# One quarter of a projection taken from the unfolded picture, the other quarters whole, and build's copies shared four and four

**Profile.** How to read it: one execution, slowest core, us unless ns; L and a number is a source line. 1 busy time by engine, 2 the same in 40 slices (tenths; PEclk the granted TensorE clock), 3 DMA queues, 4 the chain that set the end, 5 groups by cost and what they waited for, 6 DMA issues and landing times.

```text
span 116.7 us, 4761 instructions
## 1 busy us (share of the span) xinstructions
PE 97.8 (84%) x2202; PEld 71.2 (61%) x2202; DVE 48.7 (42%) x129; ACT 39.9 (34%) x104; POOL 12.0 (10%) x8
## 2 busy tenths in 40 slices
PE   7958999799999999999999977888999798726310
PEld 7823749543479857555579966877889543215310
DVE  0000458694793208577820000000001498475991
ACT  0500206647579031230430200120301139987800
POOL 8995000000000000000000000000000000402000
PEclk9999999999999999999999999999999999995555
DMA  3999999960008999910005664340000000000486
GB/s 100 357 373 393 419 443 427 362 267 3 3 8 278 439 408 442 401 72 0 6 0 124 191 189 119 100 115 0 6 6 6 6 0 0 0 0 0 180 306 234
DMA packets 6259, 19.77 MB, mean 170 GB/s; under 512 B 704, under 2 KB 1760, under 8 KB 5216
## 3 DMA queue, kind: packets, MB, share of 16 engines
q1 hardware_dynamic: 5472, 18.27, 42.2%
q10 hardware_dynamic: 768, 1.20, 2.9%
HBM read 17.38 MB, written 2.10 MB: 167 GB/s over the span
## 4 chain that ended last, share of the span: by engine, by line
PE 59%; DVE 17%; DMA 7%; ACT 6%; issue 5%; SPq 1%; POOL 1%; DVEq 0%; ACTq 0%; POOLq 0%
PE ps L862 25%; DMA x<-x_pix 7%; PE ps L673 6%; PE ps L796 5%; PE ps L778 4%; DVE xadd L573 4%; PE ps L809 4%; PE ps L741 4%; PE ps L761 4%; DVE nat L636 3%; ACT nat L389 3%; ACT nat L424 3%; PE ps L683 2%; DVE x L558 2%; DVE st L577 2%
## 5 line engine op out<-in xcount | busy, mean ns | idle before, releaser
L862 PE MATMUL ps<-x,toep 64*64 64x112 f32 (+4 forms) x720 | 18.2, 255 | 2.3 <-issue 2.2
L862 PEld LDWEIGHTS ps<-x,toep 64*64 64x64 f32 x720 | 17.4, 132 | 3.6 <-issue 2.8
L566 DVE COPY x<-ps 128x384 f32<-128x384 f32 x1 | 0.6, 558 | 30.5 <-PE ps L862 30.5
L862 PE MATMUL ps<-x,arena 64*64 64x120 f32 (+4 forms) x432 | 11.5, 255 | 1.3 <-issue 1.3
L862 PEld LDWEIGHTS ps<-x,arena 64*64 64x64 f32 x432 | 10.6, 132 | 2.1 <-issue 2.1
L345 POOL TENSOR_TENSOR gn<-gn,half 128x5 f32<-128x5 f32 (+1 forms) x2 | 2.0, 1014 | 94.5 <-DVE gn L602 94.5
L683 PE MATMUL ps<-const-float32-0.0 64*64 64x128 f32 x272 | 10.8, 316 | 0.8 <-PEq L974 0.8
L683 PEld LDWEIGHTS ps<-const-float32-0.0 64*64 64x64 f32 x272 | 9.4, 160 | 2.3 <-issue 2.3
L402 ACT COPY x<-ps 128x512 f32<-128x512 f32 x6 | 3.2, 589 | 21.8 <-PE ps L862 21.8
L339 POOL MEMSET arena<- 128x11520 f32 x1 | 9.7, 9698 | 0.0
L778 PEld LDWEIGHTS ps<-arena,x 128*64 128x64 f32 x128 | 6.8, 136 | 3.1 <-issue 3.0
(11 more groups left out here) (126 smaller groups left out, 122.0 us busy)
## 6 DMA issues: line engine op xcount, KB each, us to landing
toep<-w_toep SPq DMA_DIRECT2D x5, 1152.0 KB, 10.9
arena<-w_toep SPq DMA_DIRECT2D x8, 288.0 KB, 2.9
xadd<-x_rows SPq DMA_DIRECT2D x1, 2048.0 KB, 17.0
out<-nat SPq DMA_DIRECT2D x7, 256.0 KB, 2.0
arena<-w_toep SPq DMA_DIRECT2D x1, 1152.0 KB, 13.6
x<-x_pix ACTq DMA_DIRECT2D x4, 256.0 KB, 5.6
x<-x_pix SPq DMA_DIRECT2D x4, 256.0 KB, 7.2
nat<-x_turned SPq DMA_DIRECT2D x2, 512.0 KB, 9.8
```

What stands on the lines that cost most here:

```text
L862: last = mm(o.rearrange("p (b g) -> p b g", b=B)[:, :, g0:g1], taps(2 * t + j)[rows, 64 * (DELTA - d):64 * (DELTA - d) + 64], x1v[rows, 2 ...
```

**Old kernel.**

| what | value |
| --- | --- |
| median of 3 runs | 118.31 us |
| lowest and highest | 117.26 and 119.4 us |
| the profiled execution's own time | 118.44 us |
| its span in the profile | 116.7 us |
| TensorE busy (PE) | 97.8 us, 84% |
| VectorE busy (DVE) | 48.7 us, 42% |
| ScalarE busy (ACT) | 39.9 us, 34% |
| GpSimd busy (POOL) | 12.0 us, 10% |

**Computes.**

```python
xf = jnp.fft.fftshift(jnp.fft.fft2(x, norm='ortho'), axes=(-2, -1))     # x: 8 x 64 x 32 x 32
mag = jnp.abs(xf).mean(axis=1)
center = mag[:, h0:h0 + M, w0:w0 + M].reshape(B, M * M)                 # M = 7
hid = jax.nn.relu(center @ w1 + b1)
params = hid @ w2 + b2
kern = _aniso_kernels(params)                                           # 7 x 7, one for each picture
filt = jax.vmap(conv_one)(stacked, kern)                                # real and imaginary parts, zero padding
rr = jnp.einsum('bchw,oc->bohw', real_f, wr)
ii = jnp.einsum('bchw,oc->bohw', imag_f, wr)
x = jnp.fft.ifft2(ifftshift(complex(rr, ii)), norm='ortho').real + x
```

**Change tried.** Group 2 of the projection (`UNFOLDED`) is no longer folded. Its products take `x0` and `xr` themselves, even functions with the same weights for both, odd functions with the weights of a new fifth block of `proj`, the negative ones, for `xr`; they are 8 products where 4 were, and stand where 14 rounds of `keep_warm` stood. Group 1 is done with both halves in one place (before the build) and not one half before it and the other behind build group 1. Group 3 stands behind build group 2, where group 2 was. VectorE folds group 1's even part earlier, its odd part ahead of the sums of the taps, and group 2 not at all. VectorE gets build groups 1, 3, 5 and 7 and ScalarE 0, 2, 4 and 6. Between the two halves of the border products stand three filling products. The constants of `proj` grow from 1,024 to 1,280 columns.

```diff
-    project = np.zeros((JY, N, GF, 2, JY, N))
+    project = np.zeros((JY, N, GF + 1, 2, JY, N))
...
+    project[:, :, GF] = -project[:, :, UNFOLDED]
...
+        FOLDED = [0, 1, 3]
...
-        ON_DVE = [2, 4, 6]
+        ON_DVE = [1, 3, 5, 7]
...
@@ scalar
             for i in range(len(BUILD)):
                 if i not in ON_DVE:
-                    if i == 5:
+                    if i == 4:
                         act.wait_ge(zq_psum, 1)
                         nc.scalar.copy(zq[:, 1, :], ps[:, 3, :]).then_inc(zq_act, 1)
@@ vector
             fold(0)
             fold_odd(0)
+            fold(1)
...
-            fold(1)
+            fold_odd(1)
             dve.wait_ge(ksum_psum, 1)
...
-            fold_odd(1)
-            for k in range(2, GF):
-                fold(k)
-                fold_odd(k)
+            fold(3)
+            fold_odd(3)
             dve.wait_ge(ops_zero, 1)
             for i in ON_DVE:
                 dve.wait_ge(built, i + 1)
                 evacuate(nc.vector.tensor_copy, i, pairs_dve, built_dve)
-                if i == 4:
+                if i == 3:
                     dve.wait_ge(zq_psum, 1)
                     nc.vector.tensor_copy(zq[:, 0, :], ps[:, 2, :]).then_inc(zq_dve, 1)
@@ tensor
             project(0)
-            keep_warm(14)
+            pe.wait_ge(x_in[UNFOLDED], 16)
+            pe.wait_ge(in_xr[UNFOLDED // 2], 16)
+            for qh in range(2):
+                for turned_rows in range(2):
+                    for par in range(2):
+                        src = xr if turned_rows else x0
+                        mm(ps[64 * par:64 * par + 64, 2 + qh, :],
+                           proj[:, GF if turned_rows and not par else UNFOLDED, qh, 64 * par:64 * par + 64],
+                           src[:, UNFOLDED, :], start=False, stop=False, skip_group_check=True)
...
             last.then_inc(coef_psum, 1)
-            project(1, (1,))
+            project(1)
...
                 last.then_inc(built, 1)
-                if i == 1:
-                    project(1, (0,))
                 if i == 2:
-                    project(2)
-                if i == 4:
                     project(3)
...
             for m in range(2):
+                if m:
+                    fill(5, 3)
                 pe.wait_ge(pairs_act, BY_ACT[len(BUILD) // 2 * (m + 1) - 1])
                 pe.wait_ge(pairs_dve, BY_DVE[len(BUILD) // 2 * (m + 1) - 1])
```

More of the change, by code:

```diff
@@ L44 @@
 XH = N // 2
+UNFOLDED = 2
 HM = Q * XH
@@ L112, in constants @@
         for q in range(Q):
-            project[:, x, :, q // JY, q % JY, x] = E[:N // 2, q].reshape(GF, JY).T
+            project[:, x, :GF, q // JY, q % JY, x] = E[:N // 2, q].reshape(GF, JY).T
+    project[:, :, GF] = -project[:, :, UNFOLDED]
     for x in range(XH):
@@ L155, in build @@
         opc_rows = toep1[:, 0:2048].rearrange("p (x n) -> p x n", x=XH)
-        proj = toep1[:, 2048:3072].rearrange("p (g q n) -> p g q n", g=GF, q=2)
-        mixc_rows = toep1[:, 3072:3072 + GRP // 2 * JY * COEF].rearrange("p (g n) -> p g n", g=GRP // 2)
+        proj = toep1[:, 2048:3328].rearrange("p (g q n) -> p g q n", g=GF + 1, q=2)
+        mixc_rows = toep1[:, 3328:3328 + GRP // 2 * JY * COEF].rearrange("p (g n) -> p g n", g=GRP // 2)
         mixc = mixc_rows[0:TAPS2]
@@ L665, in _, with project @@
             mm = nc.tensor.matmul
-            def project(g, pars=(0, 1)):
+            def project(g):
                 for qh in range(2):
-                    for par in pars:
+                    for par in range(2):
                         if qh == 0:
-                            pe.wait_ge(even_ready if par else odd_ready, g + 1)
+                            pe.wait_ge(even_ready if par else odd_ready, FOLDED.index(g) + 1)
                         last = mm(ps[64 * par:64 * par + 64, 2 + qh, :], proj[:, g, qh, 64 * par:64 * par + 64],
```

**Forecast.** TensorE was taken to bound the kernel from about 24 to 38 us; removing pieces of 1.86 and 1.87 us, less waits for banks, gains about 1.7 us: 118.3 - 1.7 = 116.6 us, between 115.4 and 117.9.

**Effect.** Run time went down by 1.3%.

The changed kernel takes 117.09 us (median of 20 runs, 115.98 to 118.16) beside 118.96 us (20 runs) for the kernel before. The ratio is 0.9873, 95% interval 0.9848 to 0.9899: faster by 1.3%, about 1.5 us. The span of the profiled execution is 114.9 us (116.7 us before), and TensorE is busy for 95.3 us of it (97.8 us).

A forecast was written before the change was run, and what follows sets the result against it.

The forecast's parts named there:

- two pieces of projection: Build stretch, about 24 to 38 us: group 1's odd half (1.86 us) and group 2 (1.87 us) leave what TensorE bounds.
- A half group costs a whole one: Projection before the change: group 1's odd half alone takes 1.86 us, as long as both halves, half the columns idling.
- The unfolded products fit where warming products stood: Ahead of the tap sums: group 2's eight products take 3.74 us in the warming products' place, losing at most 0.1 us.
- TensorE would wait for banks: In the build: TensorE waits about 1.6 us for banks while VectorE copies; border products start near 32.1 us.
- The filling products: Between the border products' halves: with three filling products, the border products end near 36.7 us instead of 38.4.
- The share of the copies: Build copies: a set takes about 1.9 us on ScalarE, 2.2 on VectorE, which now has four sets and one 0.69 us copy.
- The way to the other side: Border products: bank pauses lower TensorE's clock, their 4.09 us double, time about 120.7 us; slower by over 2% had 0.06.
- The sum: Whole kernel: all behind the build moves up about 1.7 us, 118.3 - 1.7 = 116.6 us.

**Why the prediction was right, and which term of it was mis-sized.**

**The main cause.** The kernel is faster because two pieces of projection of about 1.87 us each left the stretch in which TensorE sets the pace. Each is worth about its whole length, shown one at a time: with group 2's products put back among the build products the stretch from the first build product to the first product with the pictures grew by 1.73 us and the time rose from 0.9873 to 1.0033 of the kernel before; with group 1 cut into its even and odd half again they went up by 2.03 us and to 1.002. Either one alone undoes the gain, because 2.5 us of the 3.7 us that they free are spent again: 1.2 us net on VectorE's copies of one build group, during which TensorE waits for 1.17 us, and 1.31 us on filling products. In the chain of waits the same stretch went from 14.25 to 13.07 us, and 14.25 - 3.73 + 1.2 + 1.3 gives 13.0.

**A half group costs a whole one.** The prediction took 1.86 us for the odd half of group 1 alone and dropped it. Right: put back, it took 1.86 us.

**The unfolded products fit where warming products stood.** They were to take 3.74 us and hold up the tap sums by at most 0.1 us. They took 3.6 us (17.90 to 21.51 us), and the sums still waited 0.42 us for ScalarE. Right. From the tap sums to the first build product 0.17 us was lost, which the prediction did not have.

**TensorE would wait for banks.** Forecast: about 1.6 us of waiting, the border products from 32.1 us. Measured: one wait of 1.17 us behind build group 3, for VectorE, and the border products from 32.49 us, in a trace whose build starts 0.70 us later; counted from the same start as before that is 31.8 us. Right in kind and place; the wait was taken 0.4 us too long and the start 0.3 us too late.

**The filling products: the term that was mis-sized.** The prediction let the border products end at 36.7 us "with three filling products", which leaves about 0.5 us for these. The call is `fill(5, 3)`, whose first number is the count and whose second is the PSUM bank: five products, ten records, 1.31 us on the chain. Corrected by the 0.70 us, the border products end at 37.2 us instead of 36.7. So the 1.7 us forecast for this stretch became 1.18 us: 0.3 us better in the waits, 0.8 us worse in the filling. With the filling products left out the stretch was 12.06 and 12.07 us, and the median 115.6 us in both series. Only 1.0 of the 1.31 us came back, because TensorE then waits 0.23 us for VectorE, whose copies follow each other without a break up to the second half of the border products.

**The share of the copies.** The prediction counted the four and four sets of copies but gave them no worth of their own. They have one: with VectorE at three sets and ScalarE at five the time was 1.005 of the kernel before (0.9972 to 1.0128) and the median 0.8 us over the changed kernel's, so more than half of the gain was gone, perhaps all of it. The Trainium skill (VectorE: DVE Perf Modes, section "Specifications") places ScalarE closer to PSUM and VectorE closer to SBUF. The trace agrees in so far as ScalarE is quicker at these copies from PSUM, 1.49 against 1.71 us for the rows of a group. And yet the kernel is faster with more of them on VectorE: with five sets ScalarE copied without a break from 24 to 34 us, and two of TensorE's three pauses (0.4 and 0.7 us) ended with its copies.

**The way to the other side.** It was that the pauses drop TensorE's granted clock for the border products, and the time is about 120.7 us. In both traces of the changed kernel this did not come: the clock was 1.00 through the stretch, and also without the filling products. With VectorE back at three sets of copies it did in the traced execution: the clock fell to 0.50, and the first half of the border products took 3.20 us instead of 2.05. That the three pauses ahead of it were the cause is argued and not shown. And one of the 30 executions of the changed kernel had a mean clock of 0.921, where the others had 0.942 to 0.956, and took 119.69 us, about 2 us more than most. So this rival may come true now and then, but it doesn't move the median; where the clock fell in that execution isn't known.

**The sum.** 116.6 us was forecast as 118.3 less 1.7 us; measured are 117.09 us, beside 118.96 us for the kernel before, and a gain of about 1.5 us (1.2 to 1.8 us by the interval). The chain accounts for 1.0 us of it (1.18 less the 0.17 us ahead of the build). The remaining half microsecond is not explained, and that the forecast gain came so near is in that part luck: the stretch that it was worked out for gave less. It may lie in the depthwise stretch, which took 32.5 and 32.9 us in the two traces of kernels that still have the 14 rounds of warming products (4,761 and 4,781 instructions), and 30.9 to 32.3 us in the six traces of kernels without them (4,550 to 4,570 instructions). But the same program took 31.3 us there in one execution and 32.3 us in another, so this is a pattern in eight traces and not shown. The Trainium skill (Runtime: NRT & Kernel Launch, section "Instruction fetch mechanics") says that each engine fetches its instructions in blocks of 16 KiB, or 256 instructions, through a queue of its own, the cost mostly hidden. The spacing in the traces fits: the waits put down to issue stand 128 product records and as many weight loads apart, 256 in all, or twice that. That fetching is what TensorE waits for there, or that the warming products make it longer, no run here shows.

**What to carry to other kernels.**

A product that fills only half of the columns cost as much here as the pair (1.86 and 1.87 us a group), so count such calls by their time and not by their number; and work that an idle slot can take is worth its full length if what it leaves was the limit. Once TensorE has less to do, ask at once for the next limit in the same stretch: here VectorE's copies took back 1.2 of 3.7 us, and with the filling products gone they set the pace up to the second half of the border products. Filling products on the chain of waits have to earn their place by the clock: here they cost 1.0 us net, and the clock was 1.00 without them in both traces.

**What the runs showed that was not expected.**

- The same program on the same data took 31.3 and 32.3 us for its depthwise products, with 2.3 and 3.1 us of waits put down to issue. One pair of traces therefore can't give a difference of 1 us there to a change.
- One pause of 1.17 us in the build left the granted clock at full; three pauses of 0.4, 0.7 and 0.4 us, a little more in sum, were followed by the 1.2 GHz level in one execution. In another, untraced execution the changed kernel's own mean clock was 0.921, so full clock in two traces doesn't mean full clock in all of 30 executions.
- The product that needs the small weights (the first one behind the spectrum on the chain) started between 10.9 and 12.8 us in the seven traces of the changed kernel and its edits, which load the same data in the same order; in six of them TensorE waited 0.3 to 2.0 us for the load of these weights. This scatter moves the whole span.
